# Graph layer kernel: two PSUM banks for the transposes of the dense chunk in the message stage

**Profile.** How to read it: one execution, slowest core, us unless ns; L and a number is a source line. 1 busy time by engine, 2 the same in 40 slices (tenths; PEclk the granted TensorE clock), 3 DMA queues, 4 the chain that set the end, 5 groups by cost and what they waited for, 6 DMA issues and landing times. The chain is left out here.

```text
span 2610.8 us, 38460 instructions
## 1 busy us (share of the span) xinstructions
PE 1497.4 (57%) x7126; PEld 1203.8 (46%) x7126; DVE 2097.6 (80%) x5882; ACT 1725.3 (66%) x7133; POOL 1543.3 (59%) x1313
## 2 busy tenths in 40 slices
PE   0388888888888710000026665656666666477775
PEld 0367666676677610000014444444444444366664
DVE  5477777777777779999937888889888888798986
ACT  0377777777777600188847777777777777577775
POOL 0477777767676735000048766676676673188887
PEclk9856556656565655555556766667676677677776
DMA  8434444444443300055565666556555553343342
GB/s 169 130 114 128 129 128 127 130 127 128 127 128 116 102 7 0 28 166 170 169 167 130 155 151 155 140 148 156 142 151 150 153 140 90 106 111 105 107 109 55
DMA packets 188766, 322.60 MB, mean 124 GB/s; under 512 B 77962, under 2 KB 85608, under 8 KB 188080
## 3 DMA queue, kind: packets, MB, share of 16 engines
q1 hardware_dynamic: 101380, 231.98, 28.4%
q0 software_dynamic: 87200, 88.94, 16.9%
HBM read 167.73 MB, written 128.18 MB: 113 GB/s over the span
## 5 line engine op out<-in xcount | busy, mean ns | idle before, releaser
L837 POOL DMA_INDIRECT arena<-in_x,idx x400 | 568.6, 1421 | 153.4 <-issue 106.6
L631 PE MATMUL bank<-w_ut,arena 128*128 128x129 f32 (+1 forms) x1968 | 447.9, 364 | 0.0
L601 PE MATMUL bank<-ident,arena 128*128 128x128 f32 (+1 forms) x1184 | 238.7, 347 | 325.6 <-ACT arena L507 269.2
L470 DVE BATCH_NORM_STATS2 norm_st<-arena 128x6 f32<-128x256 f32 (+1 forms) x1084 | 387.2, 417 | 33.6 <-DMA arena<-in_x 24.3
L540 ACT ACTIVATE arena<-arena,norm_nb,norm_r 128x128 f32<-128x128 f32 (+1 forms) x990 | 401.0, 481 | 15.3 <-DVE norm_nb L514 15.3
L617 ACT ACTIVATE arena<-bank 128x512 f32<-128x512 f32 (+1 forms) x296 | 169.7, 590 | 324.2 <-PE bank L601 305.3
L631 PEld LDWEIGHTS bank<-w_ut,arena 128*128 128x128 f32 (+1 forms) x1968 | 344.9, 248 | 77.8 <-issue 63.7
L601 PEld LDWEIGHTS bank<-ident,arena 128*128 128x128 f32 (+1 forms) x1184 | 180.1, 182 | 344.6 <-ACT arena L507 270.4
L1291 POOL DMA_INDIRECT edge_feat<-x_rows,idx x200 | 283.9, 1419 | 61.0 <-issue 59.8
L1518 POOL DMA_INDIRECT out_rows<-arena,idx x200 | 270.6, 1353 | 78.2 <-issue 71.5
L1291 POOL DMA_INDIRECT edge_feat<-g_rows,idx x200 | 252.5, 1263 | 92.9 <-POOL idx L1285 47.5
(11 more groups left out here) (239 smaller groups left out, 4037.3 us busy)
## 6 DMA issues: line engine op xcount, KB each, us to landing
out_rows<-arena SPq DMA_DIRECT2D x98, 512.0 KB
arena<-c_rows SPq DMA_DIRECT2D x50, 512.0 KB, 4.5
arena<-in_x POOLq DMA_DIRECT2D x50, 512.0 KB
arena<-in_x SPq DMA_DIRECT2D x48, 512.0 KB
xs_rows<-arena SPq DMA_DIRECT2D x50, 224.0 KB
xd_rows<-arena SPq DMA_DIRECT2D x50, 224.0 KB
arena<-xd_rows SPq DMA_DIRECT2D x50, 224.0 KB
g_rows<-arena SPq DMA_DIRECT2D x50, 224.0 KB
```

The lines of the kernel that those rows point to most:

```text
L470: ins = V.bn_stats(pair.rearrange("p k s -> p (k s)"), x_of(step.back(lag))[:, t:t + 2, :].rearrange("p k f -> p f k"))
L601: ins = nc.tensor.transpose(bank[self.t_banks[g]][:, t * p:(t + 1) * p], rows[:, t, :], ident[0:p, 0:p])
L631: ins = nc.tensor.matmul(self.h(it, t, self.width), self.xt[par][:, t * p:(t + 1) * p], self.wx[:, 0:self.width], start=False, stop=last a ...
L837: nc.gpsimd.indirect_dma_start(out=rows2[:, p2, k * F:(k + 1) * F], out_offset=None, in_=x, in_offset=bass.IndirectOffsetOnAxis(ap=idx2[:, ...
```

**Starting point.**

| what | before |
|---|---|
| time, median of 3 runs | 2613.96 us (2604.6 to 2619.52) |
| profiled execution, its time | 2612.46 us |
| its span in the trace | 2610.8 us |
| PE busy, whole span | 1497.4 us (57%) |
| DVE busy, whole span | 2097.6 us (80%) |
| ACT busy, whole span | 1725.3 us (66%) |
| POOL busy, whole span | 1543.3 us (59%) |
| DMA, whole span | mean 124 GB/s |

**Task.**

```python
x = _layernorm(x + _L0_gnn_ref(x, src, dst, ...), axis=-1)
...
    em = jnp.concatenate([x[src], x[dst]], axis=-1)
    em = jax.nn.relu(layer_norm(em @ msg_w + msg_b, msg_g, msg_beta))
    em = em * edge_weights[:, None]
    msgs = jax.ops.segment_sum(em, dst, num_segments=num_nodes)
...
    gate = jax.nn.sigmoid(x @ gate_w + gate_b)
    combined = jnp.concatenate([x, messages], axis=-1)
    h_new = jax.nn.relu(layer_norm(combined @ upd_w + upd_b, upd_g, upd_beta))
    return gate * h_new + (1.0 - gate) * x
x = _layernorm(x + _L1_gnn_ref(...), axis=-1)
```

**Change tried.** One line is added ahead of the message stage. From there on the first group of a dense chunk is transposed into bank 0 and the second into bank 1. `turns` is the number of banks in turn, and it makes the wait of `pe_transpose_group` (L598) one copy looser. The copies read the bank of their group (L617). The message item keeps bank 5 for both of its groups. The code of the earlier stage is built before this line and stays as it was.

```diff
         s_icp6, s_u6, s_w6, s_f6, s_cy6 = (sem(n) for n in (
             "idx6_copied", "m_u", "m_weighted", "m_summed", "carry6_ready"))
+        dense.t_banks, dense.turns = (0, 1), 2
         ring_out.unit = 16
         for ring in (ring_out, ring_fill, ring_sum):
```

**Predicted.** The prediction took a loop between ScalarE and TensorE to set the message stage's step, with no engine full. Of 0.75 us idle removed it counted 0.55 us over 50 steps, 27 us: 2614 - 27 = 2587 us, range 2570 to 2610.

**Outcome.** Run time stayed within half a per cent, down by 0.37%.

| what | before | after |
|---|---|---|
| time, median of 8 runs each | 2614.3 us (2604.6 to 2625.64) | 2607.16 us (2596.49 to 2614.5) |
| ratio of after to before | | 0.9963, 95% interval 0.9945 to 0.9981 |
| profiled execution, its time | 2612.46 us | 2605.99 us |
| its span in the trace | 2610.8 us | 2604.4 us |
| PE busy, whole span | 1497.4 us | 1523.9 us |

The kernel became faster by 7 us. PE's busy time grew by 26.5 us although it runs the same 7,126 matmuls. Only 9.1 us of this fall in the message stage (528.3 us of PE before, 537.4 after); 12.6 us fall ahead of it and 4.8 us behind it, where the code is the same. The part in the message stage is the trail to follow.

What follows compares the result with a forecast made beforehand.

Steps and rivals of the forecast that it cites:

- the sum: Message stage: 0.55 us a step taken for 50 steps, 27 us, so 2614 - 27 = 2587 us.
- a loop of TensorE and ScalarE: Message stage: dense transposes and ScalarE's copies wait on each other and set the step, 17.4 us each; no engine is full.
- this removes the 0.75 us from the loop and adds nothing: Dense chunk: second transposes run during ScalarE's first copy, ending its 0.75 us idle between copies; at most 37 us over 50 steps.
- the first copy's wait stays: ScalarE's 2.78 us idle at its first dense copy is a wait for the message products, so it was expected unchanged.
- the exchange: Dense chunk, one bank: copy 0.60 us, second transposes 0.66, copy 0.60 in strict turn, ScalarE idle 0.75 us between copies.
- The rival: Message stage: VectorE, busy for 85%, sets the step with gathers and sums; time stays about 2612 us (within 0.5%: 0.21).

**Why the prediction was wrong.**

**The range held, the size did not.** The prediction was 2587 us, 27 us faster, in a range of 2570 to 2610 us, with a chance of 0.76 for a gain over 0.5%. The kernel before measured 2614.3 us and the kernel after 2607.16 us: 7 us, a ratio of 0.9963 (0.9945 to 0.9981), so a gain within 0.5%, which had been given 0.21. The direction was right and the gain about a quarter of what was forecast. That the time lies in the range owes more to the range's width than to the sum.

**The loop was read rightly.** The prediction said that a loop of TensorE and ScalarE sets the step of the message stage, and that a second bank lets the second dense transposes run while the first group is copied. After the change they do, and ScalarE's wait between its two copies fell from 0.74 to 0.19 us in the step compared.

**The step that failed is "this removes the 0.75 us from the loop and adds nothing", with "the first copy's wait stays".** The sum priced the transposes at 0.60 and 0.66 us for four, durations that hold only at TensorE's upper clock. In the kernel before, in the step compared, the granted clock rose from 0.50 to 1.00 just before they began. When the exchange became shorter, the dense transposes moved ahead of the rise: counted from VectorE's sum of the gathered rows, with which a step is taken to start, the rise came 3.71 us into a step before and 5.13 us after in the median. The first four transposes then ran at 0.50, took 1.06 us in place of 0.60 in the median, and the wait at the first copy grew from 2.91 to 3.41 us in the step compared. There, 0.55 us was won and 0.50 us lost. The stretch from the message products to the norm factors that VectorE waits for went from 7.18 to 7.12 us there, and from 7.31 to 7.06 us in the median over the middle steps.

**The main cause of the small gain, shown by runs, is TensorE's clock.** The shorter exchange moved the dense transposes from the upper level of the clock to the lower, where the first four took 1.06 us in place of 0.60. With 42 otherwise useless transposes a step in TensorE's idle gaps and a 1.9 us ScalarE copy that restored the step's length, the stage's clock was 0.92 in place of 0.68. There the kernel with one bank took 2614.47 us and that with two banks 2584.25 us. The same change was worth 30 us. That this is so near to the forecast of 27 us is in part luck: there the starts of the two copies came together by 0.85 us (1.34 to 0.49 us) and the median step fell by 0.6 us (17.0 to 16.4 us), while the forecast had taken 0.75 us of wait and cut it to 0.55. The reverse agrees: a 512-column ScalarE copy added to the kernel after took back only what the change had brought (ratio to the kernel before 1.0, 0.9982 to 1.0018), where simple addition of 27 us would have given 1.007. In that run the eight transposes moved back under the upper clock and took 1.16 us in place of 1.84. The 1.9 us copy without the extra transposes was not run on either kernel. Against the copy as the reason for the 30 us stands that VectorE had the same room with both additions as without (27.5 us of waiting for ScalarE in 19 waits in 400 us, 24.6 us in 17 before), in steps of the same length.

**The rival was not the reason.** The strongest counter-case was that VectorE, with 14.8 us of work in a step of 17.4, sets the step. VectorE still waited 21.3 us for ScalarE in 400 us after the change (24.6 us before), so it had room. With the clock raised and no extra copy the kernel before fell to 2558.26 us, which VectorE would not have allowed had it set the step. It does become the next bound, near 15.5 us a step: there the second bank brought no more than 5 us, inside the measurement's uncertainty.

**How the lower clock holds the step.** In mid-block the rises come at 1598.7, 1615.7 and 1632.8 us in the trace before and at 1598.2, 1615.3 and 1632.4 us after, 17.1 us apart in both, and the steps between take 17.0 to 17.1 us in both. The reading here is that a step that ends early starts the next one earlier against the rise, and that more of its work then runs at 0.50 and makes it longer. No run isolates that over several steps. Why the rises kept their spacing when the work ahead of them was shortened was not tested either. Most of the gain came in other steps. In this pair of traces the stage, from the first of VectorE's 50 gather sums to the last, became 11 us shorter (855.1 to 844.0 us): 3.8 us of it in its first five steps, and most of the rest in the second to fourth step after a jump back in the engines' loops, such as one that fell from 16.47 to 15.84 us. The Trainium skill (TensorE: Matmul & The Clock Gate, "What's actually happening") states that the stretches over which the chip judges TensorE's activity are free-running and do not start anew with the kernel; the equal spacing at a shifted place in the step fits that, but no run here shows it by itself.

**What to carry to other kernels.**

Before a duration on TensorE is carried into a new schedule, look at the granted clock over exactly that stretch and ask whether the instruction will still stand behind the rise once it starts earlier. In a loop in whose every step TensorE's clock changes level, time taken out just ahead of the matmuls at the upper level can come back as slower matmuls, as it did here. Test it by filling TensorE's gaps with transposes whose results nobody uses. Here that filler alone was worth 58 us (2558.26 us against 2616.23 us measured beside it), eight times the change itself.

**What the runs showed that was not expected.**

More work on TensorE made the kernel faster: 42 extra transposes a step took the stage's clock from 0.68 to 0.90 and the time from 2616.23 to 2558.26 us.

A step at which the engines jump back in their program, every sixth, holds a pause of DVE (VectorE) ahead of its gather sum that no semaphore explains. In the waits from 1500 to 1900 us it is, before:

```profile
DVE edge_feat L1309 <- issue: 16.9, 4, 5.3
```

After:

```profile
DVE edge_feat L1310 <- issue: 18.2, 4, 5.3
```

That is 4.2 and 4.6 us each, a quarter of a step, in four of the 23 steps, and the change does not touch it.
